# Twelve mirrored tiles turned by DMA transposes instead of nine, in an attention kernel over a symmetric score matrix

## What was changed

Twelve units are queued instead of nine, and they are other ones. The second half of DH is made by ScalarE for every split unit below 30 and for the queued units above; for a queued unit it stands after the first exponentials of the next unit, for another one at the end of its own. The semaphore s_HD becomes s_HDP and s_HDA. In the steps whose unit g - 2 is diagonal (4, 7, 11, 16 and 22) low_D now stands before the transposes 2 and 3.

```diff
--- before.py
+++ after.py
@@ -135,7 +135,8 @@
         s_E = sem("s_E")
         s_mD = sem("s_mD")
         s_mX = sem("s_mX")
-        s_HD = sem("s_HD")
+        s_HDP = sem("s_HDP")
+        s_HDA = sem("s_HDA")
         s_LD = sem("s_LD")
         s_PT = sem("s_PT")
         s_HX = sem("s_HX")
@@ -164,7 +165,8 @@
         class Unit:
             pass
 
-        QUEUED = (8, 12, 16, 19, 23, 26, 28, 30, 32)
+        SHARED = 30
+        QUEUED = (4, 8, 11, 13, 17, 19, 22, 24, 26, 28, 30, 32)
         places = [(a, k) for a in range(NB) for k in range(a + 1) if (a, k) != (NB - 2, NB - 2)]
         places.append((NB - 2, NB - 2))
         units = []
@@ -175,6 +177,9 @@
             t.pair = k < a
             t.split = a >= 2 and (a, k) != places[-1]
             t.d = sum(o.split for o in units)
+            t.highA = t.split and (g in QUEUED or g < SHARED)
+            t.dA = sum(o.highA for o in units)
+            t.dP = 2 * t.d - t.dA
             t.q = sum(o.pair for o in units)
             t.queued = g in QUEUED
             t.m = sum(o.queued for o in units)
@@ -391,11 +396,15 @@
                     part = slice(2 * h, 2 * h + 2)
                     if t.queued and h == 1:
                         low_queued(t, 1)
-                    pool.wait_ge(s_mD, 2 * t.g + h + 1)
-                    nc.gpsimd.tensor_copy(DH[t.d % 2][:, part, :], M[slot(t.tileD)][:, part, :]).then_inc(s_HD, 1)
+                    if h == 0 or not t.highA:
+                        pool.wait_ge(s_mD, 2 * t.g + h + 1)
+                        nc.gpsimd.tensor_copy(DH[t.d % 2][:, part, :], M[slot(t.tileD)][:, part, :]).then_inc(s_HDP, 1)
                     if t.queued and h == 0:
                         low_queued(t, 0)
-                    pool.wait_ge(s_HD, 2 * t.d + h + 1)
+                    if h == 1 and t.highA:
+                        pool.wait_ge(s_HDA, t.dA + 1)
+                    else:
+                        pool.wait_ge(s_HDP, t.dP + h + 1)
                     nc.gpsimd.tensor_tensor(DL[t.d % 2][:, part, :], M[slot(t.tileD)][:, part, :],
                                             DH[t.d % 2][:, part, :], ALU.subtract).then_inc(s_LD, 1)
 
@@ -503,6 +512,13 @@
                 act.wait_ge(s_mX, 2 * t.q + h + 1)
                 nc.scalar.activation(XSH[:, part, :], M[slot(t.tileX)][:, part, :], ACT.Copy).then_inc(s_XSH, 1)
 
+            def high_D(t):
+                part = slice(2, C)
+                if t.d >= 2:
+                    act.wait_ge(s_aggD, t.g - 1)
+                act.wait_ge(s_mD, 2 * t.g + 2)
+                nc.scalar.activation(DH[t.d % 2][:, part, :], M[slot(t.tileD)][:, part, :], ACT.Copy).then_inc(s_HDA, 1)
+
             def mean(J):
                 act.wait_ge(s_xb, J + 1)
                 for m in range(C * J, C * J + C):
@@ -528,10 +544,11 @@
             for g in range(UNITS):
                 t, p1 = units[g], unit(g - 1)
                 for h in range(2):
-                    if g not in FINISH:
+                    if g not in FINISH or h == 0:
                         exponentials(t, h)
-                    elif h == 0:
-                        exponentials(t, 0)
+                    if h == 0 and p1 is not None and p1.queued:
+                        high_D(p1)
+                    if g in FINISH and h == 0:
                         exponentials(t, 1)
                     if t.queued and h == 1:
                         high_queued(t, 0)
@@ -547,6 +564,8 @@
                         value_high(J, by_chunk(TZ[:, 1, :]))
                         if J == NB - 2:
                             value_whole(J, by_chunk(TZ[:, 1, :]))
+                if t.highA and not t.queued:
+                    high_D(t)
                 if g == 0:
                     value(0, TZ[:, 0, :])
                     value(1, TZ[:, 1, :])
@@ -883,8 +902,10 @@
                     pe.wait_ge(s_acc, previous_close(t).addD + 1)
                 for c in range(C):
                     m = C * t.k + c
-                    if c % 2 == 0:
-                        pe.wait_ge(s_HD, 2 * t.d + c // 2 + 1)
+                    if c == 2 and t.highA:
+                        pe.wait_ge(s_HDA, t.dA + 1)
+                    elif c % 2 == 0:
+                        pe.wait_ge(s_HDP, t.dP + c // 2 + 1)
                     nc.tensor.matmul(accD[:, :], vH[:, m, :], DH[t.d % 2][:, c, :], start=t.opens and c == 0,
                                      stop=False)
                     nc.tensor.matmul(accD[:, :], vL[:, m, :], DH[t.d % 2][:, c, :], start=False, stop=False)
@@ -991,6 +1012,9 @@
                     high_D(p1)
                 elif p1 is not None and g > 1:
                     whole_D(p1)
+                alone = p1 is not None and p1.split and p2 is not None and not p2.pair
+                if alone:
+                    low_D(p1)
                 if p2 is not None and p2.pair and not soon:
                     high_X(p2)
                 if p1 is not None and p1.turned and g not in FINISH:
@@ -1001,7 +1025,7 @@
                     turned(p1, 1)
                 if p2 is not None and p2.pair and not soon:
                     low_X(p2)
-                if p1 is not None and p1.split:
+                if p1 is not None and p1.split and not alone:
                     low_D(p1)
                 if p1 is not None and p1.turned and g in FINISH:
                     turned(p1, 2)
```

## What the kernel has to compute

```python
def gnn(x, A_shape, W, bias, b):            # x 4096 x 128, A_shape 4096 x 4096 of zeros and ones
    y = jnp.linalg.norm(x, axis=-1, keepdims=True)
    A = x @ x.T / (y @ y.T)
    A = A * b
    A = jnp.tanh(A / 8.0) * 8.0
    A = jnp.exp(A) * A_shape
    A = A / jnp.sum(A, axis=-1, keepdims=True)
    x = A @ x
    return x @ W.T + bias

def reference(x, adj, W, bias, b):
    return layernorm(x + gnn(x, adj, W, bias, b), axis=-1)
```

## The kernel as it stood

| what | before |
|---|---|
| time, median of 3 runs | 349.84 us (349.74 to 350.06) |
| profiled execution, its own time | 349.47 us |
| its span | 347.5 us |
| mean granted TensorE clock | 0.995 |
| TensorE (PE) busy | 323.7 us, 93% |
| GpSimd (POOL) busy | 277.9 us, 80% |
| VectorE (DVE) busy | 253.2 us, 73% |
| ScalarE (ACT) busy | 242.3 us, 70% |
| chain that ended last | PE 47%, POOL 25%, ACT 14%, DVE 8%, issue 5% |
| DMA queue q1 | 69.7% of 16 engines |

### Profiler output for the unedited kernel

How to read it: one execution, slowest core, us unless ns; L and a number is a source line. 1 busy time by engine, 2 the same in 40 slices (tenths; PEclk the granted TensorE clock), 3 DMA queues, 4 the chain that set the end, 5 groups by cost and what they waited for, 6 DMA issues and landing times.

```text
span 347.5 us, 4839 instructions
## 1 busy us (share of the span) xinstructions
PE 323.7 (93%) x1676; PEld 174.8 (50%) x1676; DVE 253.2 (73%) x368; ACT 242.3 (70%) x411; POOL 277.9 (80%) x204
## 2 busy tenths in 40 slices
PE   5889989989998999998899998999999999999992
PEld 5445545545454544544455554545545464554632
DVE  3998977678657875678577478868868688686556
ACT  5768777668865986679568658866858578596653
POOL 2811379568999899999998999999899969889732
PEclk9999999999999999999999999999999999999997
DMA  7999949606497649918993776879779998633015
GB/s 212 408 387 423 362 193 378 240 17 241 93 360 303 242 80 347 416 22 288 277 392 86 227 319 242 286 194 358 269 163 356 226 363 203 247 60 62 1 45 197
DMA packets 50567, 83.27 MB, mean 240 GB/s; under 512 B 39024, under 2 KB 39280, under 8 KB 42352
## 3 DMA queue, kind: packets, MB, share of 16 engines
q1 hardware_dynamic: 50544, 82.98, 69.7%
HBM read 71.43 MB, written 2.10 MB: 212 GB/s over the span
## 4 chain that ended last, share of the span: by engine, by line
PE 47%; POOL 25%; ACT 14%; DVE 8%; issue 5%; POOLq 0%; DVEq 0%; ACTq 0%
PE S L836 14%; POOL DL L399 11%; POOL XSL L384 11%; ACT S L487 5%; PE accD L896 5%; PE TZ L860 5%; PE accX L914 3%; PE accX L915 3%; PE accD L876 3%; PE accD L890 3%; PE accD L888 3%; ACT S L489 3%; ACT XH L496 3%; PE accX L925 3%; ACT XSH L504 3%
## 5 line engine op out<-in xcount | busy, mean ns | idle before, releaser
L399 POOL TENSOR_TENSOR DL<-M,DH 128x1024 f16<-128x1024 f32 x64 | 136.4, 2132 | 4.4
L487 ACT ACTIVATE S<-S,scale 128x1024 f32<-128x1024 f32 x72 | 78.6, 1092 | 71.4 <-PE S L836 71.4
L702 DVE SCALAR_TENSOR_TENSOR M<-S,M 128x1024 f32<-128x1024 f32 x56 | 68.3, 1219 | 52.6 <-ACT S L489 52.6
L711 DVE SCALAR_TENSOR_TENSOR M<-S,M 128x1024 f32<-128x1024 f32 x72 | 87.5, 1216 | 12.0 <-ACT S L489 11.9
L395 POOL CAST DH<-M 128x1024 f16<-128x1024 f32 x64 | 66.4, 1037 | 30.5 <-DVE M L711 30.1
L489 ACT ACTIVATE S<-S 128x1024 f32<-128x1024 f32 x72 | 72.6, 1008 | 2.3
L836 PE MATMUL S<-xhi 128*128 128x512 f16 x144 | 54.6, 379 | 4.0 <-DVE M L711 2.5
L836 PE MATMUL S<-xlo,xhi 128*128 128x512 f16 x144 | 54.6, 379 | 0.0
L836 PE MATMUL S<-xhi,xlo 128*128 128x512 f16 x144 | 54.6, 379 | 0.0
L496 ACT ACTIVATE XH<-TZ 128x512 f16<-128x512 f32 x76 | 41.6, 596 | 16.1 <-PE TZ L860 16.1
L717 DVE TENSOR_TENSOR XL<-TZ,XH 128x512 f16<-128x512 f32 x76 | 48.6, 681 | 3.4 <-ACT XH L496 3.2
(11 more groups left out here) (114 smaller groups left out, 334.7 us busy)
## 6 DMA issues: line engine op xcount, KB each, us to landing
M<-in_adj SPq DMA_DIRECT2D x64, 1024.0 KB, 7.1
xrow<-in_x SPq DMA_DIRECT2D x8, 256.0 KB, 4.7
xT<-in_xt SPq DMA_DIRECT2D x8, 256.0 KB, 7.4
out<-xrow SPq DMA_DIRECT2D x8, 256.0 KB, 2.0
XH<-XSH SPq DMA_TRANSPOSE x9, 4.3
XL<-XSL SPq DMA_TRANSPOSE x9, 4.2
wrow<-in_wt SPq DMA_DIRECT2D x1, 64.0 KB, 3.5
biasb<-in_bias SPq DMA_DIRECT2D x1, 64.0 KB, 10.3
```

Of the source, the lines that this page charges most:

```text
L399: nc.gpsimd.tensor_tensor(DL[t.d % 2][:, part, :], M[slot(t.tileD)][:, part, :], DH[t.d % 2][:, part, :], ALU.subtract).then_inc(s_LD, 1)
L487: nc.scalar.activation(half, half, ACT.Tanh, scale=scale[:, :]).then_inc(s_tanh, 1)
L702: nc.vector.scalar_tensor_tensor(tile, S[:, part, :], PSCALE, tile, ALU.mult, ALU.mult) \
L711: nc.vector.scalar_tensor_tensor(tile, S[:, part, :], PSCALE, tile, ALU.mult, ALU.mult) \
```

## Forecast, written ahead of the run

TensorE was taken as the limit in the long middle of the kernel. From 349.8 us, less 5.9 for transposes and 1.0 for DL waits, plus 1.5 for casts delaying exponentials, came 344.4 us, range 341.3 to 348.8 us.

## Timing with the edit

Run time stayed within half a per cent, down by 0.3%.

The changed kernel takes 348.9 us (median of 8 runs, 348.56 to 349.36) against 349.9 us of before, measured beside it: a ratio of 0.997 with a 95% interval of 0.9959 to 0.9981. It is faster by 1.0 us, where 5.4 us were forecast.

A forecast was written before the change was run, and what follows sets the result against it.

The forecast's parts named there:

- TensorE as the limit, and the transposes taken off it: TensorE limits the long middle; sixteen fp32 transposes fewer for each of three more mirrored tiles save 1.96 us each, 5.9 us.
- almost no idle time: From 200 to 260 us TensorE is busy 58.2 of 60 us, so transpose savings lie on the path setting the end.
- Less waiting for DL: GpSimd gets 17 us lighter net, so most of TensorE's 3.1 us of waits for DL should go; counted as 1 us.
- The casts on ScalarE: 29 casts of about 1.0 us fit ScalarE's 71.4 us of waiting on average; 1.5 us charged for delayed exponentials.
- the dense stretch: From unit 22 on every second unit is queued; ScalarE is close to TensorE's pace there, so casts cost 1.5 us.
- The other side that I named: Casts between exponentials delay mask and score matmuls in twelve queued units, 12 plus 3 us; near 358 us; slower: chance 0.10.
- DMA transposes and moved low passes: The six added DMA transposes and the five moved low passes were taken as neutral in the sum.

## Looking back

### Why the prediction was wrong

The forecast was 344.4 us (341.3 to 348.8), from 5.9 us of transposes and 1.0 us of waits for DL saved, less 1.5 us for casts that get in the way of exponentials. Measured were 348.9 us, against 349.9 us before. The direction was right; the saving was a fifth of the forecast.

**The main cause** is the 17 casts of the straight tile's second half that ScalarE makes at the end of turned and diagonal units, on top of the twelve that it makes between exponential passes. With the 17 alone put back on GpSimd, and all else of the change kept, the kernel takes 342.5 us: they cost 6.4 us. A unit's own cast waits for VectorE's mask (32.2 us of ScalarE's idle time in front of the casts in the changed kernel, in 14 waits), then takes 1.05 us, and the next unit's tanh stands behind it although its scores are there. The delay passes through exp, mask and XL to TensorE, whose transposes of turned tiles came 0.74 us late in seven steps; waits before all transposes rose from 8.6 to 12.4 us, where they are 3.9 us without these casts. In five of the seven steps it takes both kinds of cast: the one between the exponentials makes the mask late, and with that one on GpSimd the mask is ready 1.4 to 1.9 us before the tanh can start instead of 0.0 to 0.3, so the other cast fits in between. Taking the twelve off ScalarE instead does not help, as GpSimd then holds TensorE up: 350.5 us, with 9.7 us of waits for DH and DL where the changed kernel has 1.7.

**TensorE as the limit, and the transposes taken off it.** TensorE was indeed the limit: with the 17 casts back on GpSimd it waits 6.3 us less and the kernel takes 6.4 us less, and with all casts on ScalarE cut short it waits 9.0 us less and the kernel takes 9.1 us less. But "almost no idle time" was read from busy time, which hid part of the waits: by the starts of its matmuls TensorE waited 15 us before the change, and 19 us after it. The saving was somewhat overpriced. Eight transposes hold TensorE for 0.87 us between the starts of matmuls; I had read 0.98 us from weight loads, which run ahead. Three tiles are 5.2 us, not 5.9 us. By the Trainium skill, TensorE: Matmul & The Clock Gate, section "Wait — 56ns, not 53.3ns?", matmuls of 512 columns start 215.7 ns apart at full clock; the trace agrees, with 216 ns.

**Less waiting for DL: forecast 1.0 us.** It was larger. Waits for DH and DL fell from 4.9 to 1.7 us by the starts, 3.2 us, since busy time had hidden part of them. That GpSimd needed relief is shown by the kernel with all casts on it, 350.7 us.

**The casts on ScalarE: forecast 1.5 us. This is the step that failed.** I compared 29 us of casts with 71 us of ScalarE's waiting for scores and took them to fit on average, charging something only for the dense stretch and only for the cast between the exponentials; the casts at the end of turned and diagonal units stood in the sum at nothing. With the casts cut to a fifth of their length in the same places, the kernel takes 339.8 us: their length costs 9.1 us. The 71 us were not free time at the place where the cast was put. At the end of a unit the cast has to wait for the mask, and the mask is ready just about when the next scores are (178.5 us and 178.7 us in the step of unit 19), so most of the cast's 1.05 us falls behind the scores. The term that I did charge had about the right size for what it named: with only the twelve casts between the exponentials on ScalarE, TensorE waits 1.4 us more before its scores than with none, most of it from unit 24 on, and their leaving GpSimd brings far more (350.7 to 342.5 us). I had looked for the price at these twelve alone, and it came from the other 17 and from the two kinds together.

**The other side that I named**, masks held back by the casts between exponentials up to 358 us, did not come. A kernel of about that time exists, though: nine queued units with all 29 casts on ScalarE take 359.2 us. There 20 of the casts stand at the end of their unit, TensorE waits 20.3 us before its transposes, and 1.7 us of the 9.3 us above before is a stretch at the lower granted clock; the three more queued tiles, with the moved low passes, won 10.3 us back.

**DMA transposes and moved low passes: forecast neutral.** For the DMA transposes that held: with all 24 of them the kernel reached 342.5 us at a DMA share of 0.92 from 200 to 260 us. Without the move of the low passes the kernel took 349.5 us. At a granted clock of 0.995 its five runs of 348.4 to 349.1 us are no slower than the changed kernel (348.6 to 349.4), so the move by itself saves nothing; five more at 0.990 to 0.991 took 349.8 to 350.6 us. Whether the move keeps the clock up is open. It also shifts waiting: in each of the five steps behind a moved pass TensorE waits 0.47 us before its scores, 2.4 us in all, which it does not without the move.

### What to carry to other kernels

Slack on an engine is worth something only at the place in its order where the new work stands: look at what the new instruction waits for, and whether the next thing in line will be ready by then. Here a copy between two passes that follow each other anyway cost about 0.1 us (1.4 us of waits over 12), and the same copy behind a wait for another engine's result, with the former in place, cost 0.4 us on average (6.4 us over 17). Two such copies can add up: the first makes late what the second waits for. When work moves between engines to relieve one, try each kind of instance apart: moving 12 of 29 gave 7.5 us against before, moving all of them 1.0 us.

### What the runs showed that I had not expected

TensorE's busy time fell by 2.6 us when 5.2 us of its work was gone and 4.4 us of waits had come; the times between the starts of matmuls gave the difference between the changed kernel and each other one to within 0.2 us of the measured one, but for the kernel with the low passes not moved (1.3 us by the starts, 0.5 us measured: its trace is of a run at the lower clock). Also, with twelve queued units, 12 casts of 1.04 us taken off GpSimd brought 8.2 us, while 17 taken off it alone brought 0.2 us. The 12 took 9.8 us off TensorE's waits for DH and DL, the 17 only 4.2 us, of which 3.8 us came back as waits before the transposes: the 12 stand in the units in which GpSimd also makes the two XSL passes of 2.13 us.
